# Cross attention: the sum of the softmax weights moves from a tree on GpSimd and VectorE to a chain on GpSimd and a second ones-product on TensorE

## What was changed

GpSimd no longer builds a tree: it adds the first eleven weight tiles of a half into one of two running sums, ten adds in a chain (`gather`), each waiting for the one before it. VectorE's two joins of a half are gone. TensorE's `total` makes two ones-products in one accumulation, one of the running sum and one of the half's last weight tile (`pr_last`). The reciprocals are written back into bank 5, where `normalize` reads them, so the second half's `total` now waits for `normalize` of the first half. The ring of weight tiles has 8 slots, not 6, and the output projection and the addition of its result stand one group later.

```diff
--- before.py
+++ after.py
@@ -1014,15 +1014,15 @@
 QT = (Q + P - 1) // P
 STEPS = 2 * LT
 GROUPS_OF_TWO = STEPS // 2
-SLOTS = 6
-QUADS = 3
+SLOTS = 8
+ADDS = LT - 2
 CHUNKS = 4
 TOP_PAIRS = (QT * len(TOP_AT) + 1) // 2
 EARLY_PAIRS = 5
 NO_TOPS = ((2, 0), (3, 0), (8, 0), (9, 0))
 TURN = 9
 SUM_OF_LAST, SUM_OF_FIRST = 1, 7
-OUTPUT = 4
+OUTPUT = 5
 
 
 def tops_slots():
@@ -1053,22 +1053,23 @@
 
         pr = sb("pr", [P, SLOTS, 2 * NT])
         pr_last = sb("pr_last", [P, 2 * NT])
-        pair = sb("pair", [P, 2, 2 * NT])
-        quad = sb("quad", [P, QUADS, 2 * NT])
-        whole = sb("whole", [P, 2 * NT])
+        total_w = sb("total_w", [P, 2, 2 * NT])
         raw = sb("att_raw", [P, 2, NT])
-        rden = sb("rden", [P, NT])
         att = sb("att", [P, 2, NT])
         top3 = sb("top3", [P, QT * len(TOP_AT)])
         top = sb("top", [P, QT])
         shift = sb("shift", [QT, 2, P], F16)
         sem = k.sems("cross", (
-            "scored", "exped", "weighted", "paired", "quaded", "joined", "summed", "raw", "recip", "normed",
+            "scored", "exped", "weighted", "gathered", "summed", "raw", "recip", "normed",
             "tops", "tops_used", "topped", "turned", "shift_high", "shifted", "shift_in", "out", "added", "cleared"))
 
         def weights_of(u):
             s = u % STEPS
             return pr[:, s % SLOTS, :] if s % LT < LT - 1 else pr_last[:, :]
+
+        def gathered_after(u):
+
+            return ADDS * (u // LT) + min(max(u % LT, 1), ADDS)
 
         def queries(q, b, half, c):
 
@@ -1097,24 +1098,22 @@
 
             @block.gpsimd
             def _(pool):
-                def add_two(n):
-                    pool.wait_ge(sem["exped"], 2 * n + 2)
-                    if n >= 2:
-                        pool.wait_ge(sem["quaded"], n // 2)
-                    pool.tensor_tensor(pair[:, n % 2, :], weights_of(2 * n), weights_of(2 * n + 1), ALU.add)\
-                        .then_inc(sem["paired"], 1)
-
-                def add_four(m):
-                    pool.wait_ge(sem["paired"], 2 * m + 2)
-                    if m >= QUADS:
-                        pool.wait_ge(sem["joined"], 2 * (m // QUADS) - (1 if m % QUADS < 2 else 0))
-                    pool.tensor_tensor(quad[:, m % QUADS, :], pair[:, 0, :], pair[:, 1, :], ALU.add)\
-                        .then_inc(sem["quaded"], 1)
-
-                for m in range(2 * QUADS * B):
-                    add_two(2 * m)
-                    add_two(2 * m + 1)
-                    add_four(m)
+                def gather(v, n):
+
+                    u, to = LT * v + n + 1, total_w[:, v % 2, :]
+                    pool.wait_ge(sem["exped"], u + 1)
+                    if n == 0:
+                        if v >= 2:
+                            pool.wait_ge(sem["summed"], v - 1)
+                        ins = pool.tensor_tensor(to, weights_of(u - 1), weights_of(u), ALU.add)
+                    else:
+                        pool.wait_ge(sem["gathered"], ADDS * v + n)
+                        ins = pool.tensor_tensor(to, to, weights_of(u), ALU.add)
+                    ins.then_inc(sem["gathered"], 1)
+
+                for v in range(2 * B):
+                    for n in range(ADDS):
+                        gather(v, n)
 
             @block.tensor
             def _(pe):
@@ -1176,14 +1175,15 @@
                 def total(b, half):
 
                     u = 2 * b + half
-                    pe.wait_ge(sem["joined"], 2 * u + 2)
+                    pe.wait_ge(sem["gathered"], ADDS * (u + 1))
                     if half:
-                        pe.wait_ge(sem["recip"], CHUNKS * u)
+                        pe.wait_ge(sem["normed"], u)
                     elif b >= 1:
                         pe.wait_ge(sem["added"], b)
-                    for c in range(2):
-                        ins = pe.matmul(k.banks[DL * c:DL * (c + 1), 5, 0:NT], k.ones64[:, :],
-                                        whole[:, c * NT:(c + 1) * NT], start=True, stop=True)
+                    for n, part in enumerate((total_w[:, u % 2, :], pr_last[:, :])):
+                        for c in range(2):
+                            ins = pe.matmul(k.banks[DL * c:DL * (c + 1), 5, 0:NT], k.ones64[:, :],
+                                            part[:, c * NT:(c + 1) * NT], start=n == 0, stop=n == 1)
                     ins.then_inc(sem["summed"], 1)
 
                 def output(b):
@@ -1235,7 +1235,9 @@
                     act.wait_ge(sem["scored"], u + 1)
                     if u >= SLOTS:
                         act.wait_ge(sem["weighted"], u - SLOTS + 1)
-                        act.wait_ge(sem["paired"], (u - SLOTS) // 2 + 1)
+                        act.wait_ge(sem["gathered"], gathered_after(u - SLOTS))
+                    if s % LT == LT - 1 and u >= LT:
+                        act.wait_ge(sem["summed"], u // LT)
                     act.activation(weights_of(u)[0:m, :].rearrange("p (c n) -> p c n", c=2),
                                    k.banks[0:m, bank:bank + 2, 0:NT], ACT.Exp).then_inc(sem["exped"], 1)
 
@@ -1284,30 +1286,17 @@
                     dve.scalar_tensor_tensor(shift[:, 1, :], got, -1.0, shift[:, 0, :], ALU.mult, ALU.subtract)\
                        .then_inc(sem["shifted"], 1)
 
-                def join_two(v):
-                    dve.wait_ge(sem["quaded"], QUADS * v + 2)
-                    if v >= 1:
-                        dve.wait_ge(sem["summed"], v)
-                    dve.tensor_tensor(whole[:, :], quad[:, 0, :], quad[:, 1, :], ALU.add).then_inc(sem["joined"], 1)
-
-                def join_last(v):
-                    dve.wait_ge(sem["quaded"], QUADS * v + QUADS)
-                    dve.wait_ge(sem["joined"], 2 * v + 1)
-                    dve.tensor_tensor(whole[:, :], whole[:, :], quad[:, 2, :], ALU.add).then_inc(sem["joined"], 1)
-
                 def invert(v, c):
                     dve.wait_ge(sem["summed"], v + 1)
-                    if c == 0 and v >= 1:
-                        dve.wait_ge(sem["normed"], v)
-                    at = slice(c * NT // CHUNKS, (c + 1) * NT // CHUNKS)
-                    dve.reciprocal(rden[:, at], k.banks[:, 5, at]).then_inc(sem["recip"], 1)
+                    at = k.banks[:, 5, c * NT // CHUNKS:(c + 1) * NT // CHUNKS]
+                    dve.reciprocal(at, at).then_inc(sem["recip"], 1)
 
                 def normalize(v):
                     dve.wait_ge(sem["recip"], CHUNKS * (v + 1))
                     dve.wait_ge(sem["raw"], v + 1)
                     if v >= 2:
                         dve.wait_ge(sem["out"], v // 2)
-                    dve.tensor_tensor(att[:, v % 2, :], raw[:, v % 2, :], rden[:, :], ALU.mult).then_inc(sem["normed"], 1)
+                    dve.tensor_tensor(att[:, v % 2, :], raw[:, v % 2, :], k.banks[:, 5, 0:NT], ALU.mult).then_inc(sem["normed"], 1)
 
                 def add_output(b):
                     dve.wait_ge(sem["out"], b + 1)
@@ -1317,19 +1306,13 @@
 
                     v = 2 * b
                     if b >= 1:
-                        if (g, x) == (1, 0):
-                            join_last(v - 1)
                         if (g, x) in ((2, 0), (3, 0)):
                             invert(v - 1, 2 * (g - 2))
                             invert(v - 1, 2 * (g - 2) + 1)
                         if (g, x) == (3, 1):
                             normalize(v - 1)
-                        if (g, x) == (5, 0):
+                        if (g, x) == (6, 0):
                             add_output(b - 1)
-                    if (g, x) == (4, 1):
-                        join_two(v)
-                    if (g, x) == (6, 1):
-                        join_last(v)
                     if (g, x) in ((8, 0), (9, 0)):
                         invert(v, 2 * (g - 8))
                         invert(v, 2 * (g - 8) + 1)
@@ -1337,8 +1320,6 @@
                         make_shift(b + 1)
                     if (g, x) == (9, 1):
                         normalize(v)
-                    if (g, x) == (11, 0):
-                        join_two(v + 1)
 
                 for t in range(QT):
                     first_tops(t)
@@ -1353,7 +1334,6 @@
                                 top_pair(*job)
                             between(b, g, x)
                 last = 2 * B - 1
-                join_last(last)
                 for c in range(CHUNKS):
                     invert(last, c)
                 normalize(last)
```

## What the kernel has to compute

```python
def _L1_xattn_ref(hidden_q, kv_c, Wq, w_kc_q, w_kc_kv, W_qr, W_kr, Wo):
    # here: 8 batch elements, 100 queries, 16 heads, 1444 context rows of 64
    q_hk = (hidden_q @ Wq.T).reshape(Bv, Sv, H, K)
    q_big = jnp.einsum('bshk,hkq->bshq', q_hk, w_kc_q)
    q_big = _apply_rope(q_big, ...)
    kv_r = _apply_rope(kv_c, ...)
    q_r = jnp.einsum('bshq,hqr->bhsr', q_big, W_qr)
    k_r = jnp.einsum('bld,hdr->bhlr', kv_r, W_kr)
    scores = jnp.einsum('bhsr,bhlr->bhsl', q_r, k_r)
    attn = jax.nn.softmax(scores, axis=-1)
    ctx_c = jnp.einsum('bhsl,bld->bhsd', attn, kv_r)
    ctx_lat = jnp.einsum('bhsd,hkd->bhsk', ctx_c, w_kc_kv)
    ctx = ctx_lat.transpose(0, 2, 1, 3).reshape(Bv, Sv, H * K)
    return ctx @ Wo.T
```

## Baseline

| what | value |
|---|---|
| time, median of 3 runs | 2996.16 us (2995.29 to 2997.16) |
| profiled execution: its time, its span | 2996.96 us, 2995.2 us |
| busy in the span: PE, DVE, ACT, POOL | 2490.7, 1934.9, 1072.9, 1236.9 us |
| the stretch 315 to 735 us, inside layer 0's cross attention: PE, DVE, ACT, POOL busy | 376.28, 279.64, 158.55, 278.60 us of 420 |
| granted TensorE clock in that stretch, as a share of full speed | 0.98 |
| from the ones-product at 503.19 us to the same one at 556.85 us (one batch element) | 53.66 us |

### One profiled run, no edit

The page is one execution under the profiler, slowest core; times in us unless marked ns, Lnnn a source line. Parts: engine busy times, 40 slices in busy tenths (PEclk is TensorE's granted clock), DMA queues, the critical chain, the costliest instruction groups (busy, mean ns, idle before and its releaser), DMA issues. The chain is left out here.

```text
span 2995.2 us, 40304 instructions
## 1 busy us (share of the span) xinstructions
PE 2490.7 (83%) x13670; PEld 1257.5 (42%) x13670; DVE 1934.9 (65%) x2761; ACT 1072.9 (36%) x1794; POOL 1236.9 (41%) x678
## 2 busy tenths in 40 slices
PE   2788899997999889798999598989798989483678
PEld 2454233333555556233334354556233334241345
DVE  5744677673666756677675566766676774458665
ACT  2433333333444422233334244422233334233343
POOL 4420566665000444266667100544366668015220
PEclk9978899998999989799999799989799999696779
DMA  2011000000121011000000121011000000111001
GB/s 63 15 52 51 1 1 1 1 1 26 57 61 45 13 54 51 0 1 1 1 1 1 33 63 49 1 60 44 1 1 1 1 1 1 52 39 15 19 27 48
DMA packets 68588, 71.38 MB, mean 24 GB/s; under 512 B 33878, under 2 KB 49842, under 8 KB 67990
## 3 DMA queue, kind: packets, MB, share of 16 engines
q1 hardware_dynamic: 68446, 69.52, 8.0%
HBM read 66.65 MB, written 2.69 MB: 23 GB/s over the span
## 5 line engine op out<-in xcount | busy, mean ns | idle before, releaser
L1239 ACT ACTIVATE L_xattn_pr<-banks 128x800 f32<-128x800 f32 x528 | 417.4, 835 | 781.2 <-PE banks L1161 779.3
L1104 POOL TENSOR_TENSOR L_xattn_pair<-L_xattn_pr 128x800 f32<-128x800 f32 x240 | 472.2, 1969 | 532.4 <-ACT L_xattn_pr L1239 517.8
L1267 DVE TENSOR_REDUCE L_xattn_top<-banks 128x2 f32<-128x964 f32 (+1 forms) x420 | 476.5, 1135 | 314.8 <-PE banks L1125 312.8
L1172 PE MATMUL banks<-L_xattn_pr,kv_tok 128*64 128x400 f32 x2112 | 419.1, 514 | 0.0
L1158 PE MATMUL banks<-L_xattn_q_hh,kv_hl 128*128 128x400 f16 x1152 | 300.7, 343 | 0.7 <-ACT L_xattn_pr L1239 0.5
L1161 PE MATMUL banks<-L_xattn_q_l,kv_h 128*128 128x400 f16 x1152 | 297.4, 341 | 0.0
L1111 POOL TENSOR_TENSOR L_xattn_quad<-L_xattn_pair 128x800 f32<-128x800 f32 x144 | 272.4, 1891 | 11.3
L1125 PE MATMUL banks<-kv_hl,L_xattn_q_hh 64*128 64x482 f16 x498 | 197.3, 413 | 81.1 <-DVE L_xattn_top L1267 52.6
L401 POOL MEMSET L_attn_v<- 100x4096 f32 x3 | 10.6, 3517 | 495.0 <-POOLq L120 495.0
L1544 PE MATMUL banks<-L_ffn_src_h,L_ffn_gu_h 128*128 128x400 f16 x584 | 197.5, 338 | 14.4 <-DVE L_ffn_src_l L1693 14.4
L1172 PEld LDWEIGHTS banks<-L_xattn_pr,kv_tok 128*64 128x64 f32 x2112 | 126.8, 137 | 171.1 <-issue 118.3
(11 more groups left out here) (263 smaller groups left out, 4745.3 us busy)
## 6 DMA issues: line engine op xcount, KB each, us to landing
L_ffn_gu<-in_L_ffn_gu SPq DMA_DIRECT2D x73, 256.0 KB, 2.6
L_xattn_raw<-in_L_xattn_raw SPq DMA_DIRECT2D x48, 384.0 KB, 3.0
L_ffn_dn<-in_L_ffn_dn SPq DMA_DIRECT2D x65, 128.0 KB, 2.0
L_xattn_rkr<-in_L_xattn_rkr SPq DMA_DIRECT2D x48, 80.0 KB, 3.0
ctx_raw<-in_ctx SPq DMA_DIRECT2D x8, 352.0 KB
L_attn_wo<-in_L_attn_wo SPq DMA_DIRECT2D x4, 256.0 KB, 4.3
L_ffn_expert_of<-in_L_ffn_expert_of SPq DMA_DIRECT2D x1, 1024.0 KB, 6.0
L_ffn_wd<-in_L_ffn_wd SPq DMA_DIRECT2D x1, 1024.0 KB, 4.7
```

The costliest lines, as they stand in the source:

```text
L1104: pool.tensor_tensor(pair[:, n % 2, :], weights_of(2 * n), weights_of(2 * n + 1), ALU.add)\
L1172: ins = pe.matmul(k.banks[DL * c:DL * (c + 1), 4, 0:NT], k.kv_tok[:, b, t, :], weights[:, c * NT:(c + 1) * NT], start=t == 0, stop=t == LT ...
L1239: act.activation(weights_of(u)[0:m, :].rearrange("p (c n) -> p c n", c=2), k.banks[0:m, bank:bank + 2, 0:NT], ACT.Exp).then_inc(sem["exped ...
L1267: dve.tensor_reduce(top3[:, 2 * p:2 * p + n], k.banks[:, 6:6 + n, 0:TOP], X, ALU.max)\
```

## On the chip

Faster: a run takes 3.4% less time than it did.

The changed kernel takes 2893.82 us, median of 4 runs (2891.88 to 2896.47), against 2995.82 us for the kernel before: a ratio of 0.9659, 95% interval 0.9643 to 0.9676. The profiled execution has a span of 2890.1 us, 105.1 us less than before.

A forecast was written before the change was run, and what follows sets the result against it. The prediction took TensorE to set the pace in the three cross-attention stages. Its terms, -55 - 39 - 15 + 43 = -66 us, with 10 us kept back, gave 2940 us, range 2905 to 2975.

The forecast's parts named there:

- -55 for the product's wait: Cross-attention stages, ahead of the ones-product: nearly all of TensorE's 55.3 us wait for VectorE's sums of the quads goes.
- -39 for the maxima: TensorE's 52.6 us wait for VectorE's maxima of the top tiles: about 24 x 1.64 = 39 us goes.
- -15 for slow scores: Scores after a pause: fewer pauses spare four slow pairs at 0.3 us in half of 24 batch elements, about 15 us.
- +43 for the second products: TensorE's second ones-product in each of 48 halves adds 48 x 0.89 = 43 us, all on the path.
- 10 us held back: Allowance of 10 us against the summed gain, for waits that only shrink or move.
- The strongest way to the other side: Waits return for GpSimd's chain, TensorE or ScalarE standing about 2 us more per half: about 3020 us; slower 0.07.

## Review

### Why the prediction was right in direction and short by nearly half

**The main cause.** The kernel before had VectorE join sums of weight tiles from two SBUF tiles while GpSimd was adding others, and a join that started during such an add did not get done until 0.85 us after the add's end. A join took 0.98 us alone and 2.3 to 2.7 us when it started during an add of GpSimd; 63 of 96 were long. Behind a long join stood VectorE's next maximum or the ones-product of the sums, and behind those TensorE, which sets the pace in the cross attention. This is shown, not argued: with the old tree and all of VectorE's joins kept, and GpSimd's adds merely started after the joins instead of beside them, the kernel took 2914.33 us instead of 2997.11 us in the same comparison, and the three cross-attention stages became 82 us shorter. The whole change makes them 97 us shorter, by having no joins at all. The gap between the two is small because it has two sides: with the joins kept and short, TensorE still loses 18 us ahead of the output projection, 15 us ahead of the ones-product and 5 us for the maxima; the whole change ends these waits, and pays 30 us for its second products.

**Where the 97 us are.** Between the first and the last product of each stage that weighs the context, the kernel became 95.8 us shorter. Take there each block of TensorE's products up to the start of the next and subtract what the same pair of blocks takes where nothing waits. Before, the blocks that ended in a wait were too long by 50 us ahead of the ones-product, 41 us ahead of top products (the scores computed once more for the maxima) and 16 us ahead of the output projection. Nine stretches that ran at a lower clock, each after a wait of 1.98 us ahead of the product, cost another 15 us, and small differences 3 to 4 us. After, none of this is left. That is about 126 us gained; the second product in these 45 halves costs 45 x 0.67 = 30 us; 96 remain.

**Step by step.** The prediction said that TensorE sets the pace and loses time to VectorE's joins, at the maxima and ahead of the product. Right: the waits in the record went from 52.6 to 15.1 us and from 55.3 to 7.3 us, and four idle joins per batch element, put back into the changed kernel, raised it to 2931.4 us, 37.5 us more, with 24 us more of waits for the maxima. That a join of 1.8 us in the mean is two kinds, 0.98 us and over 2.3 us, and that GpSimd makes the difference, it did not say, though the trace of the kernel before held both kinds.

Its sum was -55 for the product's wait, -39 for the maxima, -15 for slow scores, +43 for the second products, with 10 us held back. Three terms failed:

- The wait ahead of the output projection was left out without a reason, so put at nothing, though the trace showed it at 23.1 us. It fell to 10.2 us, three waits at the ends of the stages, and with the loss at each restart this is worth 16 us. With the projection alone put back into its earlier slot the kernel took 2901.9 us, 8 us more, so the later slot is about half of it. With the reciprocals in SBUF as well it took 2903.4 us, the same within the scatter, so the PSUM reciprocals are not the other half. The traces show what is: normalize, on which the projection waits, was held up by a GpSimd add before (0.66 to 1.13 us in the 18 places with a wait) and is not in the new order of GpSimd's adds (0.56 to 0.57 us in all but one, with two SBUF inputs and the earlier slot), and the wait is shorter by just that difference, 12.9 us in all before and 5.2 us then.
- The second product was priced by the duration of a row, 0.89 us, which overlaps the next instruction. From start to start it is 0.67 us, so 32 us for 48 halves and not 43.
- The 10 us held back for waits that shrink or move were not needed: outside the ends of the stages TensorE no longer waits in these stretches.

The other terms came out near, in part by luck. The 39 us for the maxima took the one wait shown, 1.64 us, for every batch element; waits of that kind stood in 21 places, and 21 short ones made up the rest of 41 us. The 15 us for slow scores supposed 12 stretches of 1.2 us; there were nine of 1.6 us. Some 5 to 8 us of the 102 lie in stages that the change does not touch, whose time varied by that much between profiles of the same code. The ring of eight weight tiles was not taken back in any run; before, TensorE waited 0.5 us in all for ScalarE's exponentials, so a longer ring could give TensorE little by itself.

**The strongest way to the other side** was that GpSimd's chain would not hide. With ten adds it hides but for a wait of 2.4 us at the end of each stage. With an eleventh, and one product only, the kernel took 2879.7 us, 14 us less than the changed kernel: 30 us of products saved inside the stages, and 16 us lost again at their ends, where TensorE waits up to 7.7 us for the chain. So the second product, which the change buys for a shorter chain, costs more than it gives in all halves but the last of a stage. A kernel with it only there was not tried, nor one with the old tree, the three waits and the later slot of the projection.

### What to carry to other kernels

When an instruction shows two durations far apart, look at what the engine beside it was doing before sizing the gain by the mean: here VectorE adds with two SBUF inputs took 0.98 us, or 2.3 to 2.7 us when they had to wait out a GpSimd add, and three waits per batch element on GpSimd's side were worth 83 us with no other change. Price an added product by the distance from its start to the next start, and collect every wait of the pacing engine in the stretch, not only those that the change names. A chain that hides behind later work does not hide in the last round, where no later work follows: here, with eleven adds in place of ten, TensorE waited up to 7.7 us for the chain there, and nowhere else.

### What the runs showed of the hardware that was not expected

An add of 128 x 800 f32 on VectorE with both inputs in SBUF and an add of GpSimd hold each other up: a VectorE add that starts during a GpSimd add takes 2.3 to 2.7 us instead of 0.98 us and ends 0.85 us after it, in 63 of 63 cases. A VectorE multiply with one input in PSUM keeps its 0.55 to 0.57 us beside a chain of GpSimd adds. GpSimd is held up in turn: before, 38 of its 432 adds in these stages took 2.3 to 2.6 us instead of 1.9 to 2.1 us; in the changed kernel all 480 take 1.87 to 1.90 us, and with the idle joins beside them 57 take 2.4 to 2.7 us.

A wait of TensorE costs more than its idle time in the record: ahead of the product at 503.19 us the record has 0.38 us, but from the start of the weighing block before it to the product it is 1.94 us, against 1.39 us where nothing waits, a loss of 0.55 us. And equal waits need not cost the same: of 18 waits of 1.98 us, nine were followed by a stretch at a lower granted clock (0.57 over 3 us in the one shown), which cost 1.6 us more each.
